# The inverse store in two DMAs, scale and bias of the scores on ScalarE, and the first two solves of a block later in their gap

### Which function is being tuned?

```python
def step(S, inp):                       # the recurrence of the attention
    qt, kt, vt, at, gkt = inp
    Sp = S * jnp.exp(gkt)[..., None]
    u = jnp.einsum('bhk,bhkv->bhv', at, Sp) + vt
    S = Sp + jnp.einsum('bhk,bhv->bhkv', kt, u)
    o = jnp.einsum('bhk,bhkv->bhv', qt, S)
    return (S, o)
...
x = _layernorm(x + attention(x))
norm = layer_norm(feat, ln_g, ln_b)     # (feat - mean) / std * ln_g + ln_b
scores = norm @ centroids.T             # 8 experts
sort_by_expert = balanced_assignment(scores)
```

### Which lines change?

Three things are changed. The store of a block's inverses is two DMAs of 64 partitions each, one for even and one for odd rows, where it was one DMA of 128 partitions with a destination of three dimensions. The layer norm's scale and bias ahead of the expert scores are applied by ScalarE while it copies the transposed rows out of PSUM, in two activations of 128 columns where it was one copy of 256; the scaled centroids, the constant row `cb` and the matmul that added it are gone. The first two solves of a block, their ScalarE copies and their places in the ring stand behind `turn_k` and `project_decays` in the same gap.

```diff
 def rounds_of(gap):
-    m = on(gap, 14)
-    if m is not None:
-        names += [("ts", 4 * m), ("ts", 4 * m + 1)]
...
     m = on(gap, 6)
     if m is not None:
         names.append(("fg", m))
+    m = on(gap, 14)
+    if m is not None:
+        names += [("ts", 4 * m), ("ts", 4 * m + 1)]
...
             def store_inverse(m):
                 sp.wait_ge(s_tt, 2 * m + 2)
-                dst = td[m].rearrange("(r t) x -> t r x", t=2)
-                sp.dma_start(dst, stage[:, 0:1024]).then_inc(s_td, 16)
+                for t in range(2):
+                    dst = td[m].rearrange("(r t) x -> t r x", t=2)[t]
+                    sp.dma_start(dst, stage[64 * t:64 * t + 64, 0:1024]).then_inc(s_td, 16)
...
-                sp.wait_ge(s_td, 16 * (m + 1))
+                sp.wait_ge(s_td, 32 * (m + 1))
...
             def score(w):
-                nc.tensor.matmul(bank("scr", w)[:, 0:8], ones_row[:, :], cb[:, :], start=True, stop=False)
                 for k in range(KH):
-                    last = nc.tensor.matmul(bank("scr", w)[:, 0:8], nt[:, k, :], cent[:, k, :], start=False,
+                    last = nc.tensor.matmul(bank("scr", w)[:, 0:8], nt[:, k, :], cent[:, k, :], start=(k == 0),
                                             stop=(k == KH - 1))
...
-                m = on(gap, 14)
-                if m is not None:
-                    solve(4 * m)
-                    solve(4 * m + 1)
...
                 m = on(gap, 6)
                 if m is not None:
                     project_decays(m)
+                m = on(gap, 14)
+                if m is not None:
+                    solve(4 * m)
+                    solve(4 * m + 1)
...
-            def copy_xh(w):
+            def affine_xh(w):
                 act.wait_ge(s_nt, w + 1)
                 act.wait_ge(s_scr, w)
-                A(nt[:, :, :].rearrange("p k n -> p (k n)"), bank("nt", w)[:, 0:D], ACT.Copy).then_inc(s_ntc, 1)
+                for k in range(KH):
+                    last = A(nt[:, k, :], bank("nt", w)[:, k * P:(k + 1) * P], ACT.Identity, bias=b_col[:, k:k + 1],
+                             scale=g_col[:, k:k + 1])
+                last.then_inc(s_ntc, 1)
```

More of the change, by code:

```diff
@@ L206, in attention @@
         g1t = sb("g1t", [H, 2, P])
-        cb = sb("cb", [1, 8])
-        ones_row = sb("ones_row", [1, P])
         og = sb("og", [P, 4, D])
@@ L245, in attention @@
         s_kb = [sem(f"k_blocks_loaded{i}") for i in range(2)]
-        s_cb = sem("score_constants")
         s_gram = sem("grams_ready")
@@ L701, in _ @@
             pe.wait_ge(s_w, 16 * 14)
-            for k in range(KH):
-                last = nc.tensor.matmul(up[0:1, 0:8], b_col[:, k:k + 1], cent[:, k, :], start=(k == 0), stop=(k == KH - 1))
-            last.then_inc(s_cb, 1)
             pe.wait_ge(s_wo, 1)
-            pe.wait_ge(s_cb, 2)
             pe.wait_ge(s_c, 1)
@@ L844, in copy_gram @@
                 if m and not hg and not uh:
-                    act.wait_ge(s_td, 16 * m)
+                    act.wait_ge(s_td, 32 * m)
                 for e in range(2):
@@ L938, in copy_scores @@
                 A(sc_sb[:, w % 4, :], bank("scr", w)[:, 0:8], ACT.Copy).then_inc(s_scc, 1)
-            def copy_xh(w):
+            def affine_xh(w):
                 act.wait_ge(s_nt, w + 1)
                 act.wait_ge(s_scr, w)
-                A(nt[:, :, :].rearrange("p k n -> p (k n)"), bank("nt", w)[:, 0:D], ACT.Copy).then_inc(s_ntc, 1)
+                for k in range(KH):
+                    last = A(nt[:, k, :], bank("nt", w)[:, k * P:(k + 1) * P], ACT.Identity, bias=b_col[:, k:k + 1],
+                             scale=g_col[:, k:k + 1])
+                last.then_inc(s_ntc, 1)
             act.wait_ge(s_w, 16 * 14)
-            act.wait_ge(s_cb, 2)
             for gap in range(-LEAD, LAST + 1):
@@ L961, in _ @@
                     copy_gated(i)
[L962 to L965, removed]
                 for g, uh in KV_AT:
@@ L986, in _ @@
                 if i is not None:
-                    copy_xh(i)
+                    affine_xh(i)
                 n = gate_pair(gap, -1)
@@ L1004, in _ @@
                     sigmoids(m)
+                m = on(gap, 14)
+                if m is not None:
+                    copy_solved(4 * m)
+                    copy_solved(4 * m + 1)
                 m = on(gap, 15)
@@ L1164, in _ @@
             last.then_inc(s_wo, 1)
[L1165 to L1170, removed]
             dve.wait_ge(s_c, 4)
```

### What does the profiler show before the change?

How to read it: one execution, slowest core, us unless ns; L and a number is a source line. 1 busy time by engine, 2 the same in 40 slices (tenths; PEclk the granted TensorE clock), 3 DMA queues, 4 the chain that set the end, 5 groups by cost and what they waited for, 6 DMA issues and landing times. The chain is left out here.

```text
span 2129.2 us, 59309 instructions
## 1 busy us (share of the span) xinstructions
PE 1593.1 (75%) x22532; PEld 1177.9 (55%) x22532; DVE 1281.8 (60%) x3945; ACT 773.8 (36%) x1663; POOL 1155.5 (54%) x1528
## 2 busy tenths in 40 slices
PE   3486686877867868769678687681489789788887
PEld 1365565655655656657557566561265465465465
DVE  4454765756756658567466584664666566566531
ACT  1344444544544545445345443330112212212322
POOL 7244646546555556365465563350446656756665
PEclk9788898988987989889779887785699999899999
DMA  1222222332322223323222332223102302202211
GB/s 34 68 76 70 70 79 85 92 82 71 105 77 75 76 86 93 81 73 101 78 71 77 91 89 69 77 78 119 40 22 78 99 25 77 97 30 74 94 45 35
DMA packets 125027, 157.34 MB, mean 74 GB/s; under 512 B 33360, under 2 KB 99936, under 8 KB 122592
## 3 DMA queue, kind: packets, MB, share of 16 engines
q1 hardware_dynamic: 115552, 128.64, 20.4%
q0 software_dynamic: 9216, 25.18, 3.6%
HBM read 86.36 MB, written 50.59 MB: 64 GB/s over the span
## 5 line engine op out<-in xcount | busy, mean ns | idle before, releaser
L1103 POOL TENSOR_TENSOR FS<-S,frow 32x512 f32<-32x512 f32 x256 | 301.6, 1178 | 199.1 <-DVE S L1304 167.9
L1304 DVE TENSOR_TENSOR S<-s,FS 32x512 f32<-32x512 f32 x256 | 175.6, 686 | 299.6 <-PE s L626 294.8
L1765 PE MATMUL e_hp<-e_ht,e_w_sb 128*128 128x512 f32 x512 | 246.7, 623 | 3.9 <-ACT e_ht L1807 3.5
L1777 PE MATMUL e_op<-e_w_sb,e_h 128*128 128x256 f32 x1024 | 245.8, 400 | 0.0
L590 PE MATMUL ring<-bd,X 128*32 128x128 f32 x2048 | 94.7, 345 | 179.1 <-DMA bd<-inverse_d 179.0
L1110 POOL TENSOR_TENSOR rs<-ve,mhalf 128x1 f32<-128x1 f32 x192 | 105.4, 549 | 222.2 <-DVE ve L1324 210.6
L1777 PEld LDWEIGHTS e_op<-e_w_sb,e_h 128*128 128x128 f32 x1024 | 200.7, 200 | 33.8 <-issue 4.1
L1074 POOL TENSOR_TENSOR rn<-ssq,mhalf 128x32 f32<-128x32 f32 x32 | 180.2, 5630 | 23.1 <-DVE ssq L1180 23.1
L590 PEld LDWEIGHTS ring<-bd,X 128*32 128x32 f32 x2048 | 77.1, 140 | 191.2 <-DMA bd<-inverse_d 184.5
L1087 POOL TENSOR_TENSOR dec<-dec,sg 128x4 f32<-128x4 f32 (+14 forms) x240 | 59.2, 247 | 198.8 <-ACT sg L825 181.2
L1816 ACT ACTIVATE e_h<-e_hp,e_b_sb 128x512 f32<-128x512 f32 x128 | 87.8, 686 | 167.0 <-PE e_hp L1765 166.9
(11 more groups left out here) (220 smaller groups left out, 3552.3 us busy)
## 6 DMA issues: line engine op xcount, KB each, us to landing
p_d<-stage SPq DMA_DIRECT2D x16, 1024.0 KB, 5.2
PB<-p_d SPq DMA_DIRECT2D x256, 64.0 KB
e_w_sb<-in_L_ffn_w SPq DMA_DIRECT2D x16, 1024.0 KB, 7.9
xr<-in_xt SPq DMA_DIRECT2D x32, 256.0 KB, 3.4
bd<-kc SPq DMA_DIRECT2D x256, 32.0 KB, 2.0
LL<-kq SPq DMA_DIRECT2D x256, 32.0 KB, 2.0
xg<-in_xt SPq DMA_DIRECT2D x32, 256.0 KB, 3.9
inverse_d<-stage SPq DMA_DIRECT2D x16, 512.0 KB
```

The lines of the kernel that those rows point to most:

```text
L1103: g_.tensor_tensor(FS[own, :, :], st, frow[own, m % 2, :, c].unsqueeze(2).to_broadcast([32, 32, 16]), ALU.mult).then_inc(s_fs, 1)
L1304: last = TT_(st, gn, fs, ALU.add)
L1765: last = nc.tensor.matmul(hp[n % 2][:, :], w1_sb[:, par, k, f * P:(f + 1) * P], ht[:, k, th * 512:(th + 1) * 512], start=(k == 0), stop=(k ...
L1777: last = nc.tensor.matmul(op[c % NOP][:, :], h1[:, f, c * P:(c + 1) * P], w2_sb[:, par, f, :], start=(f == 0), stop=(f == FT - 1))
```

### How fast was the old version?

| | before |
|---|---|
| median time, three runs | 2122.97 us |
| the profiled execution's own time | 2130.92 us |
| its span | 2129.2 us |
| granted TensorE clock, mean of the profiled execution | 0.86 |
| TensorE matmul busy | 1593.1 us (75%) |
| VectorE busy | 1281.8 us (60%) |
| ScalarE busy | 773.8 us (36%) |
| GpSimd busy | 1155.5 us (54%) |

### What did the forecast say?

The prediction took TensorE's fixed order of small tasks to bound the attention, its large stop being the first solve's wait. About 155 us from the store, 8 us from dropped matmuls and a few from the clock gave 165 us: 1958 us, range 1925 to 1993.

### Did it help?

Faster: a run takes 7.1% less time than it did.

The changed kernel takes 1973.4 us (median of 4 runs, 1967.1 to 1978.5) against 2123.23 us before: the ratio is 0.9289, 95% interval 0.9263 to 0.9315. That is 149.8 us less.

A forecast was written before the change was run, and what follows sets the result against it.

The forecast's parts named there:

- The store was slow because of its outer dimension: Store of a block's inverses: destination's outer dimension of two spreads it over little more than two of 16 engines, share 0.15.
- The store would take 4.5 to 5 us and leave a wait of 0.4 us, which saves about 155 us over 16 blocks: Before each block's first solve: both DMAs land in 4.5 to 5 us, saving 9.9 us a block, about 155 us.
- The wait of the gram stays as it is: At the gram in each block: the k blocks' loads still wait for the solves, so its wait stays unchanged.
- Work that stood behind the solves, 1.8 us a block, fills part of the wait, and the move alone would give about 2090 us: Ahead of a block's first solve: turned xh, k and decays take 1.8 us; with the store's time unchanged, about 2090 us.
- The dropped matmuls take up to 20 us and count for 8 us: In the expert scores: 0.35 us per tile, up to 20 us over 64 tiles, counted as 8 us.
- The clock should not fall as it did over a 10 us stop: At each block's first solve: without the 10 us stop the clock should not fall, which adds a few us of saving.

### Why the prediction came out nearly right, and what it missed

The main cause of the 149.8 us is the store of the inverses. It was written with a destination whose outermost dimension is two, and moved as if by two of the 16 DMA engines: 12.8 us for 512 KB at a DMA share of 0.15, with 2.04 of its packets in flight on average. TensorE takes its tasks in order, and the first solve of each block (the matmuls that multiply by the inverses) waited about 10 us in most blocks, 179.0 us in all, for what is loaded behind that store. With the store split into two DMAs of 64 rows each it takes 3.8 us at a share of 0.66, and with this split alone the kernel took 1986.6 us, 137.2 us less than before.

**The store was slow because of its outer dimension: right.** The prediction read this from the share of 0.15. With two DMAs that each kept the outermost dimension of two the store took 13.1 us at a share of 0.16; with a single DMA of 128 rows it took 2.7 to 3.5 us at 0.5 to 0.6. A split as such does nothing, and a single DMA would have done.

**The store would take 4.5 to 5 us and leave a wait of 0.4 us, which saves about 155 us over 16 blocks: nearly right.** The saving of 9.9 us a block comes to 158 us over 16. The store took 3.84 us in the block shown, where the first solve no longer waits. Over the attention the idle time of the solves fell from 179.1 to 26.7 us, by 152.4 us.

**The wait of the gram stays as it is: this step failed.** The gram is the matmul that reads the k blocks. The forecast let TensorE's lists follow 9.9 us earlier and asked only what the solves wait for; the k blocks' loads, it said, wait for the solves. But SyncE issues every DMA of a block in one row, at about 0.6 us each. The 16 loads of the inverses took it 11.4 us, then came the scores, the residual's x rows and the k blocks, whose loads started 3.1 us after the solves had made room for them, where in a block before the change they started 2.1 us after. Before the change SyncE was early enough to wait for ScalarE's copy of the turned k 14 times after the first such load, 13 us in all; in the changed kernel, where that copy stands ahead of the copies of the first two solves, it waits for nothing there after the start, so its own row ends last. From the third block on the first gram of a block waited 1.1 to 2.9 us before the change and 2.1 to 3.6 us after it. TensorE's waits for the k blocks grew from 37.4 to 53.6 us in all; with the split alone they are 40.3 us and with the move alone 45.8 us. Another 15.2 us of the 26.7 us that the solves still wait are for a residual that waits for its x rows. When the x rows were moved ahead in the row, these 15.2 us went and the k blocks' wait rose by 15.1 us, at the same time of 1973.3 us. With the store as one DMA into rows in the partitions' order, and the loads reading them there, SyncE issued the 16 loads in 8.6 us, the block took 71.9 us instead of 75.1 us and the kernel 1909.9 us; that run changed the rows' order too, so it does not show the row's length alone.

**Work that stood behind the solves, 1.8 us a block, fills part of the wait, and the move alone would give about 2090 us: the wait was right, the time was not.** The move alone gave 2112.0 us, 11.8 us less than before. The solves' wait fell by about 2 us a block, as forecast, and by 39 us in all, but 9.7 us of that are in the first block, where the solve began no earlier and 6.6 us of its wait only came back as a wait for the normalised k ahead of it. TensorE also waited 8.4 us longer for k blocks and was busy 11 us longer.

**The dropped matmuls take up to 20 us and count for 8 us: too little when alone.** The 0.35 us that the prediction read for a tile come to 22 us over 64 tiles. They had 27.4 us of busy time, and the score's change alone made the kernel 19.4 us faster. About 5.8 us of that are at the start, where TensorE's first product no longer waits for the scaled centroids; the prediction had no such term. The three parts alone sum to 137.2 + 11.8 + 19.4 = 168.4 us, and together they gave 149.8 us: beside the split the other two added 12.6 us where alone they gave 31.2 us. With the split alone the solves still waited 44.5 us for their data, so the move had less left to fill. That the rest of the difference went into SyncE's row is argued from the waits and not shown by a run.

**The clock should not fall as it did over a 10 us stop: seen.** In the wait before the change the granted clock was 0.50, that is the lower of the two levels, 1.2 GHz, and the 64 matmuls of the first solves took 3.58 us after it; with no stop ahead of them they took 1.93 us. The solves' busy time fell from 94.7 to 72.2 us, while that of the grams, which now follow a longer wait, rose from 73.0 to 86.7 us. So part of this gain moved with the wait, which the forecast did not count either.

The forecast of 1958 us and a saving of 165 us missed the measured 1973.4 us by 15 us. The waits that it took as fixed grew by about 35 us; that the total came so close is in part luck, as the score's part, of which it counted only 8 us, made up for some of that.

### What carries over to other kernels?

Look at the DMA share while one large DMA is all that is waited for: here 0.15 went with two or so of 16 engines, and the outermost dimension of the destination, two, was the reason. A layout in memory that made it 128 took 2.7 to 3.5 us in a single DMA, so try that before splitting anything. After a long wait is removed, list what the issuing engine must send between the removed wait and the next consumer, at its measured time per issue: that row, and not the transfers, may end next. Here reordering the row moved the wait from one consumer to the next and gained nothing; the run in which it got shorter gained 63.5 us.

### What did the runs show of the hardware that was not expected?

The time that SyncE spends on an issue differs with the pattern of the DMA. The loads of the inverses are 16 x 32 KB in each kernel, yet one issue has a median of 592 ns in the changed kernel and of 423 ns where the same bytes are read from rows in another order (16 loads in 8.00 to 8.63 us against 11.40 to 11.55 us), and the store as one plain DMA is issued in 0.35 us where the old one took 0.51 us. Which feature of the pattern does it stays open. The median time to landing of these loads is 1.8 us with the new order and was 2.1 us in the kernel before. The store as one DMA of 128 rows took 2.7 us in two blocks and 3.5 us in a third, where the two DMAs of 64 rows, the second issued about 0.6 us behind the first, took 3.8 us for the same bytes.
